# Attention and feed-forward on one core: V projected from its integer codes, three score banks and two output banks in PSUM, seven of ten sine products on GpSimd

**Trace summary.** One profiled execution on the slowest core, in us unless ns is written; L12 is line 12 of the kernel. 1 busy time (PEld: TensorE's weight loads), 2 busy tenths in 40 slices (PEclk: granted clock), 3 DMA queues, 4 the chain that ended last, 5 costly groups with the idle time before them and its releaser, 6 DMA issues.

```text
span 704.4 us, 14582 instructions
## 1 busy us (share of the span) xinstructions
PE 664.1 (94%) x4512; PEld 385.3 (55%) x4512; DVE 605.2 (86%) x1478; ACT 503.3 (71%) x1308; POOL 469.8 (67%) x372
## 2 busy tenths in 40 slices
PE   3789999999999999999999999999999999999996
PEld 2274657546475555746466464755647555574542
DVE  6879996798998988698998989779899889869997
ACT  4688875759579694777958686685957878387681
POOL 2998678294884957577693966939489483767700
PEclk9999999999999999999999999999999999999999
DMA  8767466436656464556556364563757645235624
GB/s 316 219 172 174 113 164 136 111 84 130 164 148 145 94 145 116 120 129 135 134 143 147 106 133 121 132 152 80 136 124 188 150 91 120 54 60 137 149 46 142
DMA packets 139275, 94.37 MB, mean 134 GB/s; under 512 B 105920, under 2 KB 106176, under 8 KB 139200
## 3 DMA queue, kind: packets, MB, share of 16 engines
q1 hardware_dynamic: 139056, 93.38, 54.9%
q10 hardware_dynamic: 144, 0.07, 0.0%
HBM read 45.18 MB, written 2.10 MB: 67 GB/s over the span
## 4 chain that ended last, share of the span: by engine, by line
PE 39%; DVE 23%; ACT 13%; POOL 10%; issue 10%; DMA 3%; SPq 1%; POOLq 0%; DVEq 0%; ACTq 0%
DVE part L1705 9%; PE ps_proj L2429 4%; PE ps_proj L2430 4%; PE ps_o L2524 4%; PE ps_o L2526 3%; PE ps_o L2525 3%; POOL rot L680 3%; DMA rope_sin<-part 3%; PE ps_o L2473 2%; PE ps_proj L2412 2%; PE ps_proj L2410 2%; PE ps_proj L2411 2%; POOL qT_lo L692 2%; PE ps_o L2475 2%; PE ps_o L2474 2%
## 5 line engine op out<-in xcount | busy, mean ns | idle before, releaser
L1705 DVE SCALAR_TENSOR_TENSOR part<-ps_proj,q_scale,part 128x512 f32<-128x512 f32 x192 | 143.2, 746 | 13.6 <-ACT part L980 4.7
L664 POOL TENSOR_TENSOR rot<-part,const 128x512 f32<-128x512 f32 x80 | 109.6, 1370 | 33.8 <-DVE part L1705 33.8
L680 POOL TENSOR_TENSOR rot<-rot,rope_sin 128x512 f32<-128x512 f32 x80 | 108.0, 1351 | 24.3 <-DVE rope_sin L1713 21.7
L2429 PE MATMUL ps_proj<-xnT_hi,wq_code 128*128 128x512 f16 x256 | 97.6, 381 | 12.1 <-DVE part L1705 10.5
L1752 DVE SCALAR_TENSOR_TENSOR prob<-ps_s,rowinv,prob 128x128 f16<-128x128 f32 (+1 forms) x256 | 93.1, 410 | 13.5 <-ACT prob L1021 13.4
L2524 PE MATMUL ps_o<-wb_hi,aT_hi 128*128 128x512 f16 x256 | 97.2, 380 | 2.8 <-DVE acc L1775 1.6
L2430 PE MATMUL ps_proj<-xnT_lo,wq_code 128*128 128x512 f16 x256 | 97.0, 379 | 0.0
L2526 PE MATMUL ps_o<-wb_hi,aT_lo 128*128 128x512 f16 x256 | 97.0, 379 | 0.0
L2525 PE MATMUL ps_o<-wb_lo,aT_hi 128*128 128x512 f16 x256 | 97.0, 379 | 0.0
L692 POOL TENSOR_TENSOR qT_lo<-rot,qT_hi 128x512 f16<-128x512 f32 x64 | 76.1, 1191 | 15.9 <-ACT qT_hi L994 15.7
L654 POOL TENSOR_TENSOR wb_lo<-b_stage,wb_hi 128x512 f16<-128x512 f32 x32 | 39.9, 1269 | 70.0 <-ACT wb_hi L949 69.5
(11 more groups left out here) (113 smaller groups left out, 1889.9 us busy)
## 6 DMA issues: line engine op xcount, KB each, us to landing
code_ring<-codes SPq DMA_DIRECT2D x80, 256.0 KB, 3.2
rope_sin<-part SPq DMA_DIRECT2D x160, 128.0 KB, 2.4
scale_buf<-scales SPq DMA_DIRECT2D x40, 256.0 KB, 4.1
w_stage<-w SPq DMA_DIRECT2D x32, 256.0 KB, 3.1
yacc<-x SPq DMA_DIRECT2D x4, 512.0 KB, 5.3
pT<-prob SPq DMA_TRANSPOSE x64, 3.8
scale_buf<-x SPq DMA_DIRECT2D x1, 1024.0 KB, 6.1
b_stage<-x SPq DMA_DIRECT2D x1, 1024.0 KB, 5.7
```

Source lines behind the costliest of these rows:

```text
L664: nc.gpsimd.tensor_tensor(rot[:, n % SLOTS, :], part[:, n % SLOTS, :], cos_t, ALU.mult).then_inc(cos_done, 1)
L680: nc.gpsimd.tensor_tensor(rot[:, n % SLOTS, :], rot[:, n % SLOTS, :], rope_sin[:, n % SLOTS, :], ALU.add).then_inc(rope_done, 1)
L1705: nc.vector.scalar_tensor_tensor(out=part[:, n % SLOTS, :], in0=ps_proj[k % 2][:, :], scalar=scale, in1=part[:, n % SLOTS, :], op0=ALU.mul ...
L2429: nc.tensor.matmul(ps_proj[k % 2][:, :], w, xnT_hi[:, k, tokens], start=True, stop=False)
```

**Old kernel.**

| | us |
|---|---|
| median of 3 runs | 706.63 |
| the profiled execution's own time | 706.49 |
| its span in the trace | 704.4 |
| TensorE (PE) busy | 664.1 (94%) |
| VectorE (DVE) busy | 605.2 (86%) |
| ScalarE (ACT) busy | 503.3 (71%) |
| GpSimd (POOL) busy | 469.8 (67%) |
| GpSimd's 40 sine products | 53.1 (1.327 each) |
| TensorE busy, 0 to 40 us | 22.27 |
| TensorE busy, 120 to 680 us, each stretch of 80 us | 77.4 to 78.9 |
| TensorE busy, 680 to 704.4 us | 16.58 |
| granted TensorE clock | 0.999 of full speed |

**Reference program.**

```python
xn = layernorm(x)                                    # x: 4 x 256 x 512, float32
w(codes, scales) = (codes - 8) * repeat(scales, 128, axis=0)
q = rope(xn @ w(q_codes, q_scales))                  # 32 heads of 128
k = rope(xn @ w(k_codes, k_scales))                  # 8 heads of 128
v = xn @ w(v_codes, v_scales)                        # 8 heads of 128
attn = softmax(q @ k.T / sqrt(128) + causal_mask)    # 4 query heads share one K and V head
s = (attn @ v) @ w(o_codes, o_scales)
h = gelu(xn @ inter_w + inter_b)                     # 512 -> 2048
g = silu(h @ output_w + output_b)                    # 2048 -> 512
out = x + s * g
```

**Patch.** V's codes are cast to float16 and projected like K and Q: four blocks of two matmuls of 512 columns for each half of the tokens, with the block's scale applied at the read-out, ScalarE the first block and VectorE the other three. The result has head dimensions on partitions, is split in two float16 parts (ScalarE and GpSimd) and turned by a transposing DMA. The scores of a head go to one of three banks in turn, the outputs to one of two. Sine products on GpSimd are K0, Q0, Q2, Q3, Q4, Q5 and Q7 in place of K0, Q1, Q3, Q4 and Q6. The lists of calls of all five engines are ordered anew throughout; of these only a piece is shown.

```diff
-SCALED = ["V", "B0", "B1", "B2", "B3"]
+SCALED = ["B0", "B1", "B2", "B3"]
...
-FILLS = ["K0", "Q0", "Q1", "Q2", "Q3", "V0", "V1", "F0", "K1", "Q4", "Q5", "Q6", "Q7", "F1"]
+FILLS = ["K0", "Q0", "Q1", "V0", "Q2", "Q3", "F0", "K1", "Q4", "Q5", "V1", "Q6", "Q7", "F1"]
...
-SINES_ON_POOL = ["K0", "Q1", "Q3", "Q4", "Q6"]
+SINES_ON_POOL = ["K0", "Q0", "Q2", "Q3", "Q4", "Q5", "Q7"]
...
+SCORE_BANKS, OUTPUT_BANKS = 3, 2
...
-        ps_s = [bank(f"ps_s{h}") for h in range(HPG)]
+        ps_s = [bank(f"ps_s{h}") for h in range(SCORE_BANKS)]
         ps_pv = bank("ps_pv")
-        ps_o = bank("ps_o")
+        ps_o = [bank(f"ps_o{i}") for i in range(OUTPUT_BANKS)]
...
+        def score_bank(g, b, h):
+            return ps_s[(4 * unit(g, b) + h) % SCORE_BANKS]
+        def output_bank(name):
+            return ps_o[OUTPUTS.index(name) % OUTPUT_BANKS]
         def output_free(pe, g, name):
-            r = OUTPUTS.index(name) - 1
+            r = OUTPUTS.index(name) - OUTPUT_BANKS
...
+            def transpose_v(g, m):
...
+                sp.wait_ge(v_lo_done, 2 * g + m + 1)
+                after(sp, pv_done, 2 * unit(g - 1, 2 * m + 1) + 2)
+                sp.dma_start_transpose(v16[:, m, :, :, :].rearrange("p s t n -> p (s t) n"),
+                                       vT16[:, m, :, :].rearrange("p s n -> p (s n)")).then_inc(v_landed[m], 16)
...
-            def scale_v(g):
-                nc.gpsimd.tensor_tensor(v_stage[:, :], v_stage[:, :], scale_buf[:, 0, :], ALU.mult
-            def split_lo_v(g):
-                nc.gpsimd.tensor_tensor(wv_lo[:, :], v_stage[:, :], wv_hi[:, :], ALU.subtract
+            def v_split_lo(g, m):
+                pool.wait_ge(v_hi_done, 2 * g + m + 1)
+                nc.gpsimd.tensor_tensor(vT16[:, m, 1, :], vT[:, :], vT16[:, m, 0, :], ALU.subtract
...
-                nc.scalar.activation(v_stage[:, :], code_ring[:, 1, :], ACT.Copy, bias=-8.0 * W_SCALE, scale=W_SCALE
+                nc.scalar.activation(wv_code[:, :], code_ring[:, 1, :], ACT.Copy, bias=-8.0, scale=1.0
-            def split_hi_v(g):
...
+            def v_first_partial(g, m):
+                act.wait_ge(v_filled, 4 * (2 * g + m) + 1)
+                nc.scalar.activation(vT[:, :], ps_proj[0][:, :], ACT.Copy, scale=v_scale[:, KT_D * g:KT_D * g + 1]
...
-            def v_split_lo(g, m):
...
+            def v_add_partial(g, m, k):
+                dve.wait_ge(v_filled, 4 * (2 * g + m) + k + 1)
...
+                nc.vector.scalar_tensor_tensor(out=vT[:, :], in0=ps_proj[k % 2][:, :],
...
             def scores(g, b, h):
-                after(pe, p_lo_done, 4 * (unit(g, b) - 1) + h + 1)
+                after(pe, p_lo_done, 4 * unit(g, b) + h + 1 - SCORE_BANKS)
...
-            def project_v(g, m):
-                for t in range(4):
-                    last = product(out[:, P * t:P * t + P], [
-                        (xnT_hi[:, k, c], xnT_lo[:, k, c], wv_hi[:, P * k:P * k + P], wv_lo[:, P * k:P * k + P])
-                        for k in range(KT_D)])
+            def project_v(g, m, k):
+                bank_free(pe, g, f"V{m}", k)
+                pe.wait_ge(v_read, g + 1)
+                w, tokens = wv_code[:, P * k:P * k + P], slice(512 * m, 512 * m + 512)
+                nc.tensor.matmul(ps_proj[k % 2][:, :], w, xnT_hi[:, k, tokens], start=True, stop=False)
+                nc.tensor.matmul(ps_proj[k % 2][:, :], w, xnT_lo[:, k, tokens], start=False, stop=True
...
             project(1, "Q3", 3)
-            project_v(1, 0)
-            scores(1, 0, 1)
-            project_v(1, 1)
-            attend(0, 3, 0)
-            ffn2(0, 1, 0, 1)
-            scores(1, 0, 2)
             ffn1(1, 0, 0, 0)
             ffn1(1, 0, 0, 1)
...
```

**Forecast.** TensorE was taken as the bound, busy 664.1 of 704.4 us. 706.6 - 15 (V) - 1.5 (second output bank) + 2 (projection and score banks) gave about 692 us; predicted 693, range 686 to 703.

**Outcome.** The kernel now needs 2.8% less time.

The changed kernel takes 687.15 us (median of 4 runs, 683.82 to 688.78) against 706.64 us before (706.52 to 706.89): ratio 0.9718, 95% interval 0.9678 to 0.9758.

What follows compares the result with a forecast made beforehand.

Steps and rivals of the forecast that it cites:

- V on TensorE: V projection: eight 512-column matmuls (1.72 us) replace 48 short ones (2.68 us), sixteen times, about 15 us less TensorE time.
- this time lies on the path: V projection on TensorE: the saving of about 15 us was counted in full, as TensorE's matmuls follow almost without a gap.
- The second output bank: Output products: a second bank should remove most of TensorE's 1.6 us wait for the single bank, counted as 1.5 us off.
- 2 us were set against it: Projection and score banks: V's four fills instead of one and a third score bank needed sooner, together 2 us lost.
- let it grow by 5 us: VectorE's busy time: 35.8 us of additions, less 19.5 of sine products and 11.0 of V's low parts, 605 to about 610.
- The strongest way to a slower kernel: VectorE, 86% busy, falls behind for projection and score banks: 25 us on top, about 717 us; chance of slower 0.09.
- 64 added fills: V's fills of the projection banks: a further TensorE wait of 0.4 us at each was the slower case's 25 us.

**Why the prediction was right on the time, and where its reasons were not.**

The forecast was 693 us, 686 to 703; measured were 687.15 us against 706.64 before. The main cause is V's shorter time on TensorE, about 14 of the 19.5 us, and it counts because the new lists leave room for it; in the old lists it was worth 2 us.

V on TensorE. The forecast took 48 short matmuls in 2.68 us against eight long ones in 1.72, sixteen times, about 15 us. That size was right: between the traces, streaming fell by 15.7 us of the 17.9 us of span, and with V made as costly on TensorE as it had been, in the changed kernel, 14 us came back (702.04 us).

That this time lies on the path was the reason given for counting it in full, and for the kernel before that is wrong. There, with nearly the same 14 us of V's matmuls left out and nothing else moved, the kernel took 704.79 us, 2.1 us less. TensorE's stops rose from 43.1 to 56.4 us, those ahead of the scores from 9.8 to 20.7 us, as it came earlier to scores whose low part of Q GpSimd had not yet made. TensorE's 94% and its few waits were read as a bound of its own; in the old lists the making of Q was so close behind that TensorE's saving went into waiting for it. Over the whole run GpSimd is busy for 67%, but for the 15.4 us ahead of a pair of such stops it was busy for 15.26, with the low part of V's weights among its work. The forecast came out although this step was wrong, because the change also orders all five lists anew, GpSimd's low parts for V among them, and divides the sine products otherwise; that this made the room was not foreseen, and so the hit on the time is in part luck. Which part of it makes the room is not settled: moving one sine product (Q7) to GpSimd in the old lists did not do it (708.65 us), and the new lists were not run with V's old work on the other engines.

The banks. The second output bank was put at 1.5 us, and 2 us were set against it for more fills through the projection banks and for three score banks, together a loss of 0.5 us. This is the mis-sized term: in place of the loss of 0.5 us, all stops together fell by 2.2 us (43.1 to 40.9). Those ahead of output products fell by 6.9 us (7.8 to 0.9), of which the forecast had read 1.6 us, a wait for an accumulation, from a view that leaves out stops shorter than a matmul's drain. The change alters much else between these two traces, so the 6.9 us are not shown to be the bank's alone. Those ahead of projections fell by 1.3 us, those ahead of scores grew by 4.1, and those ahead of attention times V by 1.9 us. What a bank is worth also depends on the order: with one output bank in the new lists the kernel took 899 us, with the additions of outputs placed earlier 745 us, where the old lists with one bank need 706. A fourth score bank beside the single output bank changed nothing that shows (899.65 against 899.21 us, in a spread of 12.6 us); what its loss costs beside two output banks is not shown.

VectorE. The forecast let it grow by 5 us, to 610; it fell by 13.3 us, to 591.9. The additions for V cost 35.9 us as forecast, and the low parts of V (11.0 us) went, but the sine products fell by 30.2 us and not by 19.5, as the 24 that were left took 0.775 us in place of 1.22. The low parts of the feed-forward weights and of its hidden layer, which read two operands in SBUF too, fell from 73.9 to 65.3 us. The strongest way to a slower kernel, VectorE falling behind for the projection and score banks, stayed away, but is real (its figure of 64 added fills counts 16 that were there before as fills of a whole half; 48 are added). Two sine products put back on VectorE, one of them ahead of its transfer, made 707.60 us, with TensorE waiting 8.4 us for accumulations and 8.7 us for V's additions. With that one product four calls later it was 695.20 us. So 12 of those 20 us went with a stop at a badly placed call, and 8 us go with the two products being on VectorE in these places; whether other places would save those too is open. TensorE's clock has a share in both, as these runs have stretches at 1.2 GHz and the changed kernel almost none: by the granted clocks (0.985 to 0.993, then 0.991 to 0.997, against 0.999) an estimate is 4 of the 12 us and up to 3 of the 8.

The remaining difference, 706.64 - 687.15 = 19.5 us against the profiled 18.1 us (706.49 to 688.36), is within the spread of the changed kernel's runs, 683.82 to 688.78 us.

**What to carry to other kernels.**

An engine at 94% with two others at 86% and 67% behind in-order lists need not be what sets the time: a saving on it counts only if the chains that feed it have room. Here one saving of 14 us was worth 2 us in the old kernel and 14 us in the new. The place to look was the wait that grew (the low part of Q) and the busy time of the engine behind it in the stretch just ahead (15.26 of 15.4 us), not the shares of the whole run (67%).

Look at a wait for a transfer in an in-order engine's list before counting its load: in the new kernel moving one call four places gave 12 us at nearly equal busy time. It pays only where the engine's results are waited for: in the old kernel, taking VectorE's waits for its transfers away by giving the call to GpSimd cost 4 us. Lists written for two output buffers cannot be run with one for free (58 to 210 us here); what a second buffer is worth in lists written for one was not run, and the waits of that kernel do not tell it.

**What the runs showed of the hardware.**

A product of two operands in SBUF on VectorE took 0.68 us when GpSimd was idle, and longer when GpSimd was in an operation. From the kernel before, VectorE's timeline (start, duration):

```profile
320.00 1.49 DVE L1713 TENSOR_TENSOR rope_sin<-rope_sin,const 128x512 f32<-128x512 f32 x1
```

and GpSimd's at the same time:

```profile
319.68 1.26 POOL L664 TENSOR_TENSOR rot<-part,const 128x512 f32<-128x512 f32 x1
```

GpSimd's operation ends at 320.94 us and VectorE's at 321.49, 0.55 us later, so it seems to have waited for the first to end. The same holds throughout: 35 of the 40 products of the kernel before started inside an operation of GpSimd, and none of them ended less than 0.54 us after it (median 0.55); the other five took 0.69 us. Over all sine products on VectorE (duration, min/median/max, in ns), before and then after:

```profile
L1713 DVE TENSOR_TENSOR rope_sin<-rope_sin,const x40: 684/1298/1824, 30.4 to 660.7; 128x512 f32<-128x512 f32 x40
```

```profile
L1564 DVE TENSOR_TENSOR rope_sin<-rope_sin,const x24: 674/680/1470, 30.6 to 638.3; 128x512 f32<-128x512 f32 x24
```

What a product costs thus depends on what GpSimd does at that moment, and so on the order of the lists. The division between the engines is not what changed it: with 40 on VectorE again, but in the new lists, they took 0.789 us each (19 started inside an operation of GpSimd), and in the old lists with eight more on GpSimd the 32 left took 1.25 us each. After the change 11 of the 24 started so. The additions for V and the partial products of Q, whose one operand lies in PSUM, kept their 0.746 us in both kernels. The Trainium skill, in "GPSIMD Engine Reference", section "Specifications", says that GpSimd shares its SBUF interfaces with VectorE and that they contend when a VectorE instruction has two SBUF inputs; the traces agree, with up to 1.1 us for one instruction (0.68 to 1.82).
